# Attention scores in two float32r parts, both passes of a pair sharing the rows of the array

### Which function is being tuned?

```python
qkv = q @ in_proj_weight.T + in_proj_bias          # split into qh, kh, vh, heads of D = 16
qh = qh / math.sqrt(d)
scores = jnp.einsum('bhid,bhjd->bhij', qh, kh)
rel = jnp.clip(pos[None, :] - pos[:, None], -K, K) + K        # K = 64
bias_r = jnp.einsum('bhid,rd->bhir', qh, rel_pe)
bias = jnp.take_along_axis(bias_r, rel, axis=-1)
attn = softmax(scores + bias, axis=-1)
out = jnp.einsum('bhij,bhjd->bhid', attn, vh)
```

### What was edited?

Queries and keys are stored as two float32r parts (three products, 48 rows, and two shift rows, in 64 rows), feature by feature. Pass 1 reads rows 0 to 63 of the operands and pass 2 rows 64 to 127; each operand is loaded into both halves. TensorE issues them alternately. Pass 2 goes by blocks of 128 keys against four chunks of 512 queries, so that the four partition quarters of `ps_acc` hold four chunks of queries and nothing is left to add. Scores of pass 2, biases and shifts share a ring of three banks. One VectorE instruction takes the second maximum of a tile and keeps the window. Values are stored once per batch. The first pair's bias goes ahead of the other loads. Before the first block of pass 2, 32 products of constants are issued.

```diff
-PARTS = 3
-KROWS = 6 * D
+PARTS = 2
+KROWS = 3 * D
+LAG, SLOTS, QS, FILLS = 4, 3, 4, 32
-        q_bias = [sb(f"q_bias{j}", [KROWS, L], BF16) for j in range(3)]
-        q_stack = [sb(f"q_stack{j}", [P, L], BF16) for j in range(3)]
-        ka = [sb(f"ka{j}", [P, LA], BF16) for j in range(3)]
-        kb = [sb(f"kb{j}", [P, L], BF16) for j in range(3)]
+        q_st = [sb(f"q_st{j}", [P, L], F32R) for j in range(QS)]
+        ka = [sb(f"ka{j}", [P, LA], F32R) for j in range(SLOTS)]
+        kb = [sb(f"kb{j}", [P, L], F32R) for j in range(SLOTS)]
-        ps_t = [ps(f"ps_t{j}", [P, CH], F32) for j in range(2)]
+        ps_ring = [ps(f"ps_ring{j}", [P, CH], F32) for j in range(3)]
-        ps_misc = ps("ps_misc", [P, CH], F32)
+        rows1 = slice(0, 64)
+        rows2 = slice(64, 128)
...
             def tile_max(s, buf, t):
...
+                dve.tensor_reduce(maxima[buf][:, t, 0:1], ps_a[:, :], AX.X, ALU.max).then_inc(max_a, 1)
-                dve.tensor_reduce(maxima[:, t, 1:2], ps_b[:, 0:6 * P], AX.X, ALU.max)
-                dve.tensor_tensor_reduce(out=s_win[j][:, t, :], in0=ps_b[:, 6 * P:8 * P], in1=bias_win[:, t, :], scale=1.0,
+                dve.tensor_tensor_reduce(out=kept, in0=ps_b[:, :].rearrange("p (a w) -> p a w", a=2),
+                                         in1=bias_win[:, 0:t + 2:t + 1, :], scale=1.0, scalar=-3.0e38,
+                                         op0=ALU.add, op1=ALU.max, accum_out=maxima[buf][:, t, 1:2]).then_inc(max_b, 1)
...
             def pass1_bank(s, t, part):
+                lhs = q_st[s % QS][rows1, t * P:(t + 1) * P]
+                if part == 3:
+                    last = pe.matmul(out[:, CH:CH + RB], lhs, ka[j][rows1, t * P:t * P + RB], start=True, stop=True)
                 for place, right, n, many in runs(far_blocks(t)):
+                    if place // TC == part:
+                        last = pe.matmul(out[:, col:col + many * P], lhs, src[rows1, n * P:(n + many) * P], start=True, stop=True)
...
+            def pass2_far(s, t, u, done):
...
+                        last = pe.matmul(out[:, at * P:to * P], src[rows2, n * P:(n + 1) * P],
+                                         q_st[r % QS][rows2, (q0 + at) * P:(q0 + to) * P], start=True, stop=True)
...
+            def weigh(s, t):
...
+                for c in range(NC):
+                    last = pe.matmul(ps_acc[32 * c:32 * c + 32, :], v_head[r % 3][:, n, :], probs[:, 4 * (n % 2) + c, :],
+                                     start=n == 0, stop=n == NT - 1)
...
+            def step(s):
+                for t in range(NT):
+                    if (s, t) == (1, LAG):
+                        fill_array(s, t)
+                    for u in range(4):
+                        win = has_exp(s, t) and has_win(*block_of(s, t), u)
+                        if has_exp(s, t):
+                            pass2_open(s, t, u)
+                            if win and u == 2:
+                                pass2_win(s, t, u, False)
+                            pass2_far(s, t, u, not (win and u == 1))
+                        if has_pair(s):
+                            pass1_bank(s, t, u)
+                        if u == 1 and t % 2 == 0 and has_pair(s + 1):
+                            bias_pair(s, t)
+                        if win and u == 1:
+                            pass2_win(s, t, u, True)
+                        if u == 3 and has_weigh(s, t):
+                            weigh(s, t)
+                    if t == 0 and has_pair(s - 1):
+                        turn_shift(s)
...
 # project
-                            dve.tensor_tensor(rest[c % 2][:, :, :], whole[c % 2][:, :, :], parts[g][:, 0, :, cols],
-                                              ALU.subtract).then_inc(rest_done, 1)
-                            dve.wait_ge(rest_done, u + 1)
-                            dve.tensor_copy(parts[g][:, 1, :, cols], rest[c % 2][:, :, :]).then_inc(second_done, 1)
+                            dve.tensor_tensor(parts[g][:, 1, :, cols], whole[c % 2][:, :, :], parts[g][:, 0, :, cols],
+                                              ALU.subtract).then_inc(low_done, 1)
-                        pool.tensor_tensor(parts[g][:, 2, :, cols], rest[c % 2][:, :, :], parts[g][:, 1, :, cols],
-                                           ALU.subtract).then_inc(third_done, 1)
```

More of the change, by code:

```diff
@@ L9 @@
 BF16 = mybir.dt.bfloat16
+F32R = mybir.dt.float32r
 I32 = mybir.dt.int32
@@ L56, in window_blocks, with attention @@
     return [tile, (tile + 1) % NT]
-def attention(nc, q_parts, ka_parts, kb_parts, pe_parts, values, skew, heads_out, turns, x_rows, pairs=NH):
+def attention(nc, q_parts, ka_parts, kb_parts, pe_parts, values, skew, heads_out, turns, x_rows):
     with ExitStack() as ctx:
@@ L84, in attention @@
+        s_win = sb("s_win", [P, 3 + 2 * NT, RB], F32)
         probs = sb("probs", [P, 8, CH], F32)
[L85 to L88, removed]
+        acc = sb("acc", [P, CH], F32)
+        maxima = [sb(f"maxima{j}", [P, NT, 2], F32) for j in range(2)]
         neg_max = sb("neg_max", [P, NT], F32)
-        max_parts = sb("max_parts", [P, NC, 2, TC], BF16)
@@ L108, in attention @@
+        k_loaded2 = [sem(f"k_loaded2_{j}") for j in range(SLOTS)]
+        v_loaded = [sem(f"v_loaded{j}") for j in range(2)]
+        v_spread = sem("v_spread")
         half_a = sem("half_a")
@@ L129, in attention @@
-        acc_stored = [sem(f"acc_stored{j}") for j in range(2)]
+        acc_stored = sem("acc_stored")
         turned = sem("turned")
         block = ctx.enter_context(nc.Block())
[L134 to L142, removed]
@@ new lines, in load_queries2, with load_keys2 @@
+            def load_queries2(s):
+                if s < QS:
+                    sp.wait_ge(q_zero, 2 * s + 1)
+                else:
+                    sp.wait_ge(ring_ready, RING[("exp", s - QS + 2, LAG - 1, 3)] + 1)
+                load_queries(s, 64, q_loaded2[s % QS])
+            def load_keys2(s):
+                if s < SLOTS:
+                    sp.wait_ge(keys_set, 4 * s + 4)
+                else:
+                    sp.wait_ge(ring_ready, RING[("exp", s - SLOTS + 2, LAG - 1, 3)] + 1)
+                load_keys(s, 64, k_loaded2[s % SLOTS])
@@ L193, in step @@
[L193 to L232, removed]
+                    sp.dma_start(bias_win[:, NT:NT + 1, 0:RB - P // 2], image[:, TC - 1:TC, 0:RB - P // 2]).then_inc(win_loaded[c], 16)
+                sp.dma_start(bias_win[:, 1 + t0 + lo:1 + t0 + hi, 0:RB], image[:, lo:hi, 0:RB]).then_inc(win_loaded[c], 16)
+            def step(s):
+                if has_pair(s - 1):
+                    store_shift(s - 1)
+                if has_pair(s + 1):
+                    write_skew(s + 1, 0)
+                if has_pair(s) and s > 0:
+                    read_skew(s, NC - 1)
+                if has_pair(s + 2):
+                    load_pass1(s + 2)
+                    load_queries2(s + 2)
+                if has_pair(s + 1):
+                    load_keys2(s + 1)
+                if has_pair(s - 2):
+                    store_acc(s - 2)
+                if has_pair(s + 1):
+                    load_values(s + 1)
+                    for c in range(1, NC):
+                        write_skew(s + 1, c)
+                        read_skew(s + 1, c - 1)
+                if 2 <= s < 2 + B:
+                    sp.dma_start(x_rows[s - 2, :, E:XR], turns).then_inc(turned, 16)
@@ L233, in _ @@
+            load_queries2(0)
+            sp.wait_ge(zero_done, 32)
+            for c in range(NC):
+                write_skew(0, c)
+            load_pass1(0)
+            load_queries2(1)
+            for c in range(NC):
+                read_skew(0, c, first=True)
+            load_keys2(0)
+            load_values(0)
+            load_pass1(1)
+            for s in range(NH + 2):
+                step(s)
+            sp.wait_ge(acc_stored, 16 * NC * NH)
             sp.wait_ge(turned, 16 * B)
@@ L277, in step @@
-            def step(s, j, pass1=True, pass2=True, before=True):
-                for c in range(NC):
-                    if pass2 and (c > 0 or before):
-                        sum_quarters(s - 1, c - 1) if c else sum_quarters(s - 2, NC - 1)
-                    if pass1:
-                        chunk_shift(s, j, c)
-            step(0, 0, pass2=False)
-            step(1, 1, before=False)
-            for i in range((pairs - 4) // steps):
-                for j in range(steps):
-                    step(3 * i + 2 + j, (2 + j) % 3)
@@ new lines, in _, with shift_tiles, spread_values @@
+            pool.wait_ge(const_done, 4)
+            for j in range(1, SLOTS):
+                set_keys(j)
+            pool.wait_ge(keys_set, 4 * SLOTS)
+            def shift_tiles(s, buf, lo, hi):
+                at = 2 + NT * buf
+                shift = neg_max[:, lo:hi].rearrange("p (t w) -> p t w", w=1).broadcast_to([P, hi - lo, RB])
+                tiles = s_win[:, at + lo:at + hi, :]
```

(225 more changed lines are left out.)

440 lines of the change are left out of this document (146 added, 294 removed).

### What does the profiler show before the change?

The page is one execution under the profiler, slowest core; times in us unless marked ns, Lnnn a source line. Parts: engine busy times, 40 slices in busy tenths (PEclk is TensorE's granted clock), DMA queues, the critical chain, the costliest instruction groups (busy, mean ns, idle before and its releaser), DMA issues. The chain is left out here.

```text
span 4488.7 us, 73528 instructions
## 1 busy us (share of the span) xinstructions
PE 3951.3 (88%) x25307; PEld 1625.0 (36%) x25308; DVE 3301.4 (74%) x6674; ACT 2894.3 (64%) x5484; POOL 2769.0 (62%) x1887
## 2 busy tenths in 40 slices
PE   7719999999999999999999999999999999572783
PEld 4403333333333333333333333333333333362562
DVE  7728777777777777777777787777777775358354
ACT  5415777777777777777777777777777777210352
POOL 3324666666666666666666666666666666331574
PEclk9857999999999999999999999999999999775897
DMA  5655433333333333333333333333433330560455
GB/s 186 203 173 164 138 110 111 115 113 110 112 113 108 113 113 114 114 115 110 110 116 112 110 113 113 108 113 110 116 115 114 111 110 32 165 228 1 102 138 137
DMA packets 440301, 539.84 MB, mean 120 GB/s; under 512 B 38128, under 2 KB 377744, under 8 KB 437904
## 3 DMA queue, kind: packets, MB, share of 16 engines
q1 hardware_dynamic: 405616, 494.47, 36.8%
q0 software_dynamic: 13312, 20.98, 2.5%
q10 hardware_dynamic: 21024, 19.93, 1.3%
HBM read 306.58 MB, written 232.36 MB: 120 GB/s over the span
## 5 line engine op out<-in xcount | busy, mean ns | idle before, releaser
L304 ACT ACTIVATE a_probs<-a_ps_t 128x512 f32<-128x512 f32 x4096 | 2233.7, 596 | 758.5 <-PE a_ps_t L450 543.9
L366 DVE TENSOR_REDUCE a_maxima<-a_ps_a 128x1 f32<-128x1024 f32 x1024 | 1252.5, 1223 | 647.2 <-PE a_ps_a L419 642.2
L267 POOL TENSOR_TENSOR a_acc<-a_acc,a_zeros 17x512 f32<-17x512 f32 x768 | 967.7, 1260 | 326.4 <-ACT a_acc L317 286.2
L524 PE MATMUL a_ps_acc<-a_probs,a_v_head 128*17 128x512 f32 x8192 | 1081.6, 598 | 0.0
L371 DVE TENSOR_REDUCE a_maxima<-a_ps_b 128x1 f32<-128x768 f32 x1024 | 980.4, 957 | 48.5 <-DMA a_bias_win<-between_skew 10.7
L257 POOL TENSOR_TENSOR a_s_win<-a_s_win,a_neg_shift 128x1024 f32<-128x1024 f32 x256 | 484.4, 1892 | 784.9 <-DVE a_neg_shift L362 784.9
L450 PE MATMUL a_ps_t<-a_q_stack,a_ka 98*128 98x512 bf16 (+3 forms) x2304 | 802.3, 349 | 57.2 <-ACT a_probs L304 33.0
L450 PE MATMUL a_ps_t<-a_q_stack,a_kb 98*128 98x512 bf16 (+3 forms) x2048 | 713.6, 349 | 47.1 <-ACT a_probs L304 17.0
L269 POOL TENSOR_TENSOR a_acc<-a_acc 17x1024 f32<-17x1024 f32 x256 | 602.5, 2353 | 20.1
L419 PE MATMUL a_ps_a<-a_ka,a_q_stack 96*128 96x512 bf16 (+3 forms) x1664 | 595.4, 359 | 2.0 <-DVE a_maxima L366 1.6
L419 PE MATMUL a_ps_b<-a_kb,a_q_stack 96*128 96x256 bf16 (+3 forms) x1664 | 516.1, 312 | 12.2 <-DVE a_maxima L372 12.0
(11 more groups left out here) (211 smaller groups left out, 3729.5 us busy)
## 6 DMA issues: line engine op xcount, KB each, us to landing
between_skew<-a_bias_rows SPq DMA_DIRECT2D x256, 512.0 KB, 4.4
a_bias_win<-between_skew SPq DMA_DIRECT2D x128, 512.0 KB, 3.8
a_bias_win<-between_skew SPq DMA_DIRECT2D x128, 384.0 KB, 3.3
a_ka<-between_ka_parts SPq DMA_DIRECT2D x64, 204.0 KB
between_q_parts<-p_parts SPq DMA_DIRECT2D x48, 256.0 KB
between_kb_parts<-p_parts SPq DMA_DIRECT2D x48, 256.0 KB
a_q_bias<-between_q_parts SPq DMA_DIRECT2D x64, 192.0 KB
a_q_stack<-between_q_parts SPq DMA_DIRECT2D x64, 192.0 KB
```

The lines of the kernel that those rows point to most:

```text
L267: pool.tensor_tensor(acc[rows, c % 2, g, :], acc[part, c % 2, 0, :], zeros[part, :], ALU.add).then_inc(acc_step, 1)
L304: act.activation(probs[:, 4 * (t % 2) + k, :], ps_t[k % 2][:, :], ACT.Exp).then_inc(exp_done, 1)
L366: dve.tensor_reduce(maxima[:, t, 0:1], ps_a[:, :], AX.X, ALU.max).then_inc(max_a, 1)
L524: last = pe.matmul(ps_acc[32 * g:32 * g + VW, :], v_head[j][:, 4 * (t % TC) + g, :], probs[:, 4 * (t % 2) + g, :], start=t % TC == 0, stop ...
```

### How long did it take before?

| what | value |
|---|---|
| time, median of 3 runs | 4486.03 us (4478.89 to 4486.91) |
| profiled execution, own time | 4490.53 us |
| its span in the profile | 4488.7 us |
| busy share of the span: TensorE, VectorE, ScalarE, GpSimd | 88%, 74%, 64%, 62% |
| mean granted TensorE clock | 0.943 |
| 0 to 240 us, the projection: TensorE busy in 60 to 120 us | 48.49 us, clock 0.88 |
| VectorE's cast of the second parts, line 738, until 230 us | 28 instructions, 49.1 us |
| 240 to 300 us, TensorE busy | 3.97 us |
| 3800 us to the end, all behind the attention | 688 us, TensorE busy 399.48 us |

### Did it help?

Change in run time: -11.2%.

The kernel after takes 3982.06 us (median of 3 runs, 3980.46 to 3983.01) against 4486.03 us: ratio 0.888, 95% interval 0.886 to 0.890, faster by 504 us. The profiled execution spans 3980.3 us at a mean granted TensorE clock of 0.945.

A forecast was written before the change was run, and what follows sets the result against it. TensorE was taken to bound the attention. About 505 us saved there and 30 us in the projection gave 4486 - 535 = 3950 us, range 3770 to 4300.

The forecast's parts named there:

- the attention loop: Attention over some 63 pairs: 8 us saved a pair, from 54.1 to 46 us, about 505 us in all.
- the start: Projection ahead of attention: one cast and one GpSimd subtraction less per unit against more bytes stored, counted as 30 us saved.
- overlap fully: Score products on TensorE: pass one and pass two in separate array halves run together, cutting 25.5 us a pair to 13.
- TensorE needs 40 us a pair: TensorE in attention: scores fall from 25.5 to 13 us, other work unchanged; 43 us with weight loads partly unhidden.
- The scores: Both passes' score products on TensorE: 25.5 us a pair becomes 13, with some weight loads left unhidden on top.
- Three engines close together: Attention pair: TensorE, VectorE and ScalarE at 40 to 43 us, tied by ring banks and maximum buffers, take 46 us.
- VectorE was priced well: VectorE in attention: one pass over 1024 columns replaces a reduction and a masked maximum, 40 us a pair.
- the tie between the engines: Attention pair: three ring banks and two maximum buffers tie the engines, lifting 40 to 43 us to 46 us.
- The projection: Projection: loses a cast and a GpSimd subtraction per unit but stores more bytes, counted as 30 us saved.
- The strongest other way: TensorE scores: float32r takes two cycles a column, or halves don't overlap and shorter matmuls cost more; about 4600 us; slower 0.11.

### Why the prediction came out close, with two terms off

The prediction gave 3950 us in a range of 3770 to 4300 and faster; the time is 3982.06 us. That it came so close is partly luck: the attention loop gave 429.5 us instead of 505, and the start 79.8 us instead of 30, so two misses of 75 and 50 us went opposite ways.

**The main cause: the two halves of the array run at once.** The prediction said that the two passes' products, in separate row halves, would overlap fully. In the kernel after, a product of pass 2 and one of pass 1 start within 0.01 us of each other, and with both passes put in the same half the kernel took 4730 us, 748 us more, and slower than the kernel before by 5%. The overlap is worth more than the whole gain of 504 us. That run also pays each exposed weight load singly, so its 748 us are the overlap's price in this order of issue, not of columns alone. The Trainium skill, "TensorE: Matmul & The Clock Gate", Why this matters for your kernels, says that products in distinct row groups run concurrently, with starts at most 4 ns apart; this trace agrees, within its 0.01 us.

**The step that failed: TensorE needs 40 us a pair, "say 43" with weight loads.** It measured 46.9 us. The scores fell from 25.5 to 18.7 us instead of 13 to 16; transposes, weighing and biases, taken as unchanged, rose from 27.1 to 28.2 us. Float32r does stream nearly as fast as bfloat16: 512 columns every 0.24 us in a continued stretch with the halves taken one behind the other, against 0.22 us before. What was mis-sized is what four-byte operands cost at a turn. Behind each full float32 product, the weighing and the transposes, the next pair of products starts 0.33 us later instead of 0.22. There are two such places in each of 16 tiles, so 32 x 0.11 = 3.5 us a pair. With the score operands read as bfloat16 from the same tiles, in the same order, the first pair is followed after 0.24 us, TensorE is busy 43.2 us a pair, and the whole took 3759.77 us, 222 us less, or 3.5 us a pair. (By 0.24 instead of 0.22 the same count gives about 3 us.) So with two-byte operands the predicted 43 us would have held; the term that was too small is that of the float32r operands. With pass 2 cut into twice as many products the time rose only by 14 us, so it is not a cost of every product. The first load behind the weighing begins only as its product does, and the next load of the same half 0.11 us later; with the operands read as bfloat16, 0.01 us later. That the weight load is what takes the 0.11 us fits all these rows; no run took the load away alone. The Trainium skill, "TensorE: Matmul & The Clock Gate", Weight-path perf modes, says that the fast weight load is on for 128 weights whose type is not FP32. The rows, 0.18 us a load for float32r and 0.09 to 0.10 us for bfloat16, fit that if float32r counts as FP32; but a full float32 load of 128 columns, for the transposes, took 0.14 us, so the type's width alone does not order them.

**Three engines close together give 46 us: measured 47.24, for another reason.** VectorE was priced well: the merged maximum takes 1225 ns like the reduction, and its total is 39.1 us a pair for 40 predicted. ScalarE has 38.4 us for 39.5. But the tie between the engines, put at 3 us, is smaller: with half of the exponentials' columns left out the time fell by 62 us, 1 us a pair. TensorE alone sets nearly all of the pair. So 46 was near because TensorE's own 43 was too low and the tie too high.

**The projection: 30 us predicted, some 60 measured.** The prediction counted a cast and a GpSimd subtraction less against more bytes. It left out that VectorE's remaining subtraction becomes faster without GpSimd beside it: before, the same operation took 1758 ns at best and 4210 at the median. The view of that line before:

```profile
L735 DVE TENSOR_TENSOR p_rest<-p_whole,p_parts x32: 1758/4210/4219, 18.8 to 249.1; 128x1536 f32<-128x1536 f32 x32
```

Three rows of the kernel before show when it is slow (start, duration):

```profile
100.17 1.76 DVE L735 TENSOR_TENSOR p_rest<-p_whole,p_parts 128x1536 f32<-128x1536 f32 x1 [2.84 <-ACT p_parts L691]
...
103.80 3.09 POOL L673 TENSOR_TENSOR p_parts<-p_rest,p_parts 128x1536 bf16<-128x1536 f32 x1 [5.65 <-DVE p_parts L738]
104.30 4.21 DVE L735 TENSOR_TENSOR p_rest<-p_whole,p_parts 128x1536 f32<-128x1536 f32 x1
```

With GpSimd idle it took 1.76 us; the next one, begun while GpSimd's subtraction ran from 103.80 to 106.89 us, ended 1.6 us behind that one. After, all 32 take 1757 to 1759 ns. The last parts are made at 183.6 us instead of 245.1. With a copy on VectorE and a subtraction on GpSimd put back, the median was 4293 ns again and the kernel took 4031.53 us, 49 us more. The copy and the slower subtraction came back together there, so the slowdown has no price of its own. The Trainium skill, "SBUF — State Buffer", Who interferes with whom, says that VectorE and GpSimd share a port pair as an exclusive lock; the rows above agree, VectorE's end lying about a lone duration behind GpSimd's. Of the 79.8 us that run gave back 52.4 at the first exponential; the other 27.4 us stay open. The copy put back was shorter (1225 ns, the cast before 1753), the stores of the parts go in fewer and larger pieces (before, ScalarE waited 53.4 us for them in the first 230 us; after, for none), and the first pair's bias goes first; none of these was tried alone.

**The strongest other way did not happen.** It wanted float32r at two cycles a column, or halves that don't overlap. Neither is seen: 0.24 us for 512 columns is near bfloat16's rate, and the starts coincide. Its price of about 4600 us for halves that don't overlap was near the 4730 us of the run with both passes in one half.

### What carries over to other kernels?

Where a matrix product has 64 rows or fewer, put two independent streams into the two row halves, issue them alternately, and check in the timeline that their starts coincide: here that carried more than the whole gain. Count, beside columns, the turns between full float32 products and the others, since each exposed 0.11 us here with four-byte operands. But do not gather work that gives the next engine nothing to do into one block longer than the ring between them covers, as moving the weighing next to the transposes cost 432 us. When an engine is freed of work, look for instructions elsewhere that ran slower beside it.

### What did the runs show of the hardware?

- Two float32r products of 512 columns in separate row halves start within 0.01 us and together take 0.33 us behind a full float32 product, where a pair in bfloat16 took 0.24 us and one bfloat16 product on 96 or 98 rows 0.22 us; in one half, float32r took 0.24 us each in a continued stretch.
- The order of issue alone, with the same products, moved the time from 3982 to 4414 us: with three banks between TensorE and ScalarE, two blocks without scores, transposes of 0.4 to 0.7 us and weighing of 1.0 us, were covered while they stood apart, and one block of both was not: TensorE then waited 57.9 of 460 us for a free bank.
- VectorE's subtraction over 1536 elements with both inputs in SBUF: 1.76 us alone, 4.2 to 4.3 us at the median beside GpSimd's subtraction of 3.1 to 3.4 us.
- TensorE's granted clock was 1.00 (its higher level, 2.4 GHz) both before and after in the steady stretch. In the projection, 60 to 120 us, it was 0.88 before, with TensorE busy 48.49 us, and 1.00 after, with 58.05 us.
- Ahead of the first block of pass 2 the clock stood at 0.50 (the lower level, 1.2 GHz), with TensorE busy 9.24 of 10 us (280 to 290 us, after). After, the 32 products of constants ran from 292.62 us for 5.68 us, and from 300 us on it was 1.00. Before, without them, it was 0.91 from 380 to 390 us, as pass 2 began, and 1.00 from 390 us on. What these products save was not tried alone.
